# Row logits of both heads of a pair issued together on TensorE, in a macaron transformer block

### What does this kernel compute?

```python
qkv = (x @ Wqkv + bqkv)                       # 16 heads of width 8
std_logits = einsum('bhid,bhjd->bhij', q, k) * dh ** (-0.5)
lines_h = plucker_lines(x @ W1p, x @ W2p)     # 6 numbers a head and token
plucker_bias = einsum('bhic,bhjc->bhij', lines_h, lines_h @ J6.T)
logits = std_logits + plucker_bias * plucker_scale
attn = softmax(where(causal, -inf, logits))
out = (attn @ v) @ Wout + bout
```

### What was edited?

`row_logits` takes two banks at once and issues the matmuls of the two heads alternately; each bank is signalled at its own last matmul. The wait of `next_fills(2)` asks that all but one of the earlier fills were read. The small transpose of the maxima goes ahead of the third fill's matmuls instead of behind them. In each part (two of the former fills) the row logits of both heads come first, then the transposed logits, then the transposes of later pairs, then the values.

```diff
@@ -1139,30 +1139,33 @@
 
                 return slice(HP * hh, HP * (hh + 1))
 
-            def next_fill():
+            def next_fills(n):
+
                 nonlocal fills
-                if fills >= 3:
-                    pe.wait_ge(m_free, fills - 2)
-                fills += 1
-                return M[(fills - 1) % 3]
+                fills += n
+                if fills > 3:
+                    pe.wait_ge(m_free, fills - 3)
+                return [M[(fills - n + i) % 3] for i in range(n)]
 
             def maxima(a, m):
                 pe.wait_ge(m_free, FILLS * (a + 1))
                 return nc.tensor.transpose(m[0:2 * NT, 3 * P:], mx[:, a, :], ident[:])
 
-            def row_logits(a, part, hh):
-
-                m = next_fill()
-                for t in ((0, 1), (2,), (3,))[part]:
+            def row_logits(a, part):
+
+                banks, ts = next_fills(2), ((0, 1), (2,), (3,))[part]
+                if part == 1 and a:
+                    maxima(a - 1, banks[0])
+                for t in ts:
                     w = P * (t + 1)
                     o = P if t == 1 else 0
 
                     wide = max(w, 2 * P)
-                    last = nc.tensor.matmul(m[:, o:o + wide], qt[head(hh), a, P * t:P * (t + 1)], kt[head(hh), a, 0:wide],
-                                            start=True, stop=True)
-                if part == 1 and hh == 0 and a:
-                    last = maxima(a - 1, m)
-                last.then_inc(m_full, 1)
+                    for hh, m in enumerate(banks):
+                        last = nc.tensor.matmul(m[:, o:o + wide], qt[head(hh), a, P * t:P * (t + 1)],
+                                                kt[head(hh), a, 0:wide], start=True, stop=True)
+                        if t == ts[-1]:
+                            last.then_inc(m_full, 1)
 
             def logits(p, g):
 
@@ -1224,17 +1227,21 @@
             for s in range(NP):
                 turned_now = [(cat, a) for a in TURNED_IN.get(s, ()) for cat in (qcat, kcat)]
                 pe.wait_ge(t_free, 2 * (s + 1))
-                for i in range(6):
-                    row_logits(s, i // 2, i % 2)
-                    if turned_now and (s < 2 or i % 2 == 0):
-                        turn_pair(*turned_now.pop(0))
-                    if (s, i) in LOGITS:
-                        logits(*LOGITS[s, i])
-                    if (s, i) in VALUES:
-                        values(*VALUES[s, i])
+                for part in range(3):
+                    now = [(s, 2 * part), (s, 2 * part + 1)]
+                    row_logits(s, part)
+                    for i in now:
+                        if i in LOGITS:
+                            logits(*LOGITS[i])
+                    for _, i in now:
+                        if turned_now and (s < 2 or i % 2 == 0):
+                            turn_pair(*turned_now.pop(0))
+                    for i in now:
+                        if i in VALUES:
+                            values(*VALUES[i])
 
             logits(NP - 3, 2)
-            maxima(NP - 1, next_fill()).then_inc(m_full, 1)
+            maxima(NP - 1, next_fills(1)[0]).then_inc(m_full, 1)
             values(NG - 2, TILES[0])
             logits(NP - 2, 0)
             logits(NP - 2, 1)
```

### Where does the old version spend its time?

The page is one execution under the profiler, slowest core; times in us unless marked ns, Lnnn a source line. Parts: engine busy times, 40 slices in busy tenths (PEclk is TensorE's granted clock), DMA queues, the critical chain, the costliest instruction groups (busy, mean ns, idle before and its releaser), DMA issues.

```text
span 237.5 us, 3493 instructions; the slowest of 8 cores (234.3 to 237.5 us)
## 1 busy us (share of the span) xinstructions
PE 222.8 (94%) x1124; PEld 156.5 (66%) x1124; DVE 178.1 (75%) x464; ACT 129.6 (55%) x231; POOL 113.6 (48%) x126
## 2 busy tenths in 40 slices
PE   7499999999999869899999999999999999999994
PEld 2176888788788544766665544455678888888871
DVE  4457778988988967796699982383677898878664
ACT  2356574677476140464567868303657567766540
POOL 3105686889877420021013435200467587777650
PEclk9979999999999958999999999999999999999999
DMA  4995049963431300000000000000004980000001
GB/s 115 285 276 155 11 78 221 323 150 91 132 96 40 129 0 4 0 0 1 3 3 1 4 1 4 0 0 3 0 1 145 250 224 6 0 1 0 3 0 44
DMA packets 16386, 16.63 MB, mean 70 GB/s; under 512 B 1904, under 2 KB 10736, under 8 KB 16368
## 3 DMA queue, kind: packets, MB, share of 16 engines
q1 hardware_dynamic: 16096, 16.27, 25.2%
q10 hardware_dynamic: 272, 0.13, 0.2%
HBM read 16.07 MB, written 0.29 MB: 69 GB/s over the span
## 4 chain that ended last, share of the span: by engine, by line
PE 60%; DVE 20%; ACT 6%; issue 6%; DMA 3%; POOL 2%; SPq 1%; DVEq 0%; ACTq 0%
PE psum L994 13%; PE psum L995 13%; PE psum L996 12%; DVE shared L727 6%; PE psum L1161 5%; PE psum L1076 4%; PE psum L1202 4%; ACT shared L523 4%; PE psum L1131 3%; DMA w_raw<-in_L_ffn_w_down 3%; DVE w_lo L779 2%; PE psum L1179 2%; POOL qt L423 2%; DVE qt L735 2%; DVE xn L933 1%
## 5 line engine op out<-in xcount | busy, mean ns | idle before, releaser
L423 POOL TENSOR_TENSOR qt<-shared,qt 128x512 fp32r<-128x512 f32 x62 | 89.4, 1443 | 58.8 <-DVE qt L735 33.0
L727 DVE TENSOR_TENSOR shared<-psum,shared 128x512 f32<-128x512 f32 x62 | 42.6, 688 | 22.8 <-ACT shared L523 22.1
L530 ACT CAST qt<-shared 128x512 fp32r<-128x512 f32 x46 | 28.6, 621 | 42.2 <-DVE shared L727 42.2
L994 PE MATMUL psum<-xt_hi,w_hi 128*128 128x512 f32 x128 | 51.1, 399 | 0.0
L995 PE MATMUL psum<-xt_lo,w_hi 128*128 128x512 f32 x128 | 51.0, 398 | 0.0
L996 PE MATMUL psum<-xt_hi,w_lo 128*128 128x512 f32 x128 | 50.6, 395 | 0.0
L523 ACT ACTIVATE shared<-psum 128x512 f32<-128x512 f32 x62 | 36.8, 596 | 6.1 <-PE psum L996 5.2
L779 DVE TENSOR_TENSOR w_lo<-w_raw,w_hi 128x512 fp32r<-128x512 f32 x39 | 32.4, 832 | 0.0
L994 PE MATMUL psum<-qt,w_hi 128*128 128x512 f32 (+1 forms) x66 | 27.0, 409 | 4.1 <-POOL qt L423 4.0
L1076 PE MATMUL psum<-idle 128*128 128x512 bf16 x102 | 27.6, 418 | 1.2 <-DVE idle L845 1.2
L994 PEld LDWEIGHTS psum<-xt_hi,w_hi 128*128 128x128 f32 x128 | 24.3, 190 | 6.1 <-DVE shared L727 0.3
(11 more groups left out here) (161 smaller groups left out, 278.9 us busy)
## 6 DMA issues: line engine op xcount, KB each, us to landing
shared<-cw_dram SPq DMA_DIRECT2D x16, 256.0 KB, 6.7
w_raw<-in_L_ffn_w_gate SPq DMA_DIRECT2D x14, 256.0 KB, 3.8
w_raw<-in_L_ffn_w_up SPq DMA_DIRECT2D x14, 256.0 KB, 4.3
w_raw<-in_L_ffn_w_down SPq DMA_DIRECT2D x14, 256.0 KB, 5.3
qt<-mt SPq DMA_DIRECT2D x16, 2.0 KB
out<-x_sb SPq DMA_DIRECT2D x4, 64.0 KB, 1.6
shared<-in_L_attn_Wqkv SPq DMA_DIRECT2D x1, 192.0 KB, 4.3
bias<-in_L_attn_bqkv SPq DMA_DIRECT2D x1, 192.0 KB, 4.5
```

Of the source, the lines that this page charges most:

```text
L423: nc.gpsimd.tensor_tensor(h_lo[:, f, :], h_buf[:, f % 2, :], h_hi[:, f, :].bitcast(F32), ALU.subtract).then_inc(lo_done, 1)
L530: nc.scalar.copy(h_hi[:, f, :], h_buf[:, f % 2, :]).then_inc(hi_done, 1)
L727: nc.vector.tensor_tensor(h_buf[:, f % 2, :], U[buffer(n, f)], s_buf[:, f % 2, :], ALU.mult).then_inc(h_done, 1)
L994: nc.tensor.matmul(o, a_hi, b_hi, start=start, stop=False)
```

### How long did it take before?

| | us |
|---|---|
| median of 3 runs (lowest, highest) | 238.98 (238.95, 240.51) |
| the profiled execution's own time | 239.38 |
| span of its slowest core in the trace | 237.5 |
| TensorE matmul busy | 222.8 (94%) |
| VectorE busy | 178.1 (75%) |
| ScalarE busy | 129.6 (55%) |
| GpSimd busy | 113.6 (48%) |

### What was expected?

The prediction took TensorE to bound steps 0 and 1 and VectorE steps 2 and 3. Its terms, -1.5 + 0.6 - 0.3 + 0.2 = -1.0 us, gave 238.0 us, range 236.5 to 239.6.

### Did it help?

New time over old: 1.0088, so slower.

| | before | after |
|---|---|---|
| median, us (19 runs each, in turn on one chip) | 238.95 | 241.3 |
| ratio, with its 95% interval | | 1.0088 (1.0066 to 1.011) |
| the profiled execution's own time, us | 239.38 | 242.56 |
| span of its slowest core, us | 237.5 | 240.7 |

The changed kernel is 0.9% slower. Two of its 19 runs, one of them 262.9 us, were in a slower state in which cores of a die run at a lower clock; the ratio leaves them out. The profiled execution is the slowest of the other 17, so the trace shows a little more loss (242.56 us) than the median.

The account below looks back on a forecast made before the run.

Parts of the forecast that it names:

- The mean clock is full there: Between 108 and 143 us, where TensorE fills three PSUM banks and VectorE takes row maxima, the mean clock is full.
- Issued together, the row logits of a pair take 0.55 us instead of 0.8: Steps 0 and 1, bounded by TensorE: two heads' matmuls share the array, removing about 1.5 us over six parts.
- TensorE already waits 5.4 us for VectorE, and VectorE 3.5 us for row logits: Waits read from the profile before, cited ahead of putting the extra cost at 0.1 us a part.
- The wait for two of three banks: A pair's first fill waits one release more: 0.6 us lost in steps 2 and 3, 0.2 us in steps 4 to 7.
- Steps 4 to 7 gain 0.3 us: Values already stand between row logits and logits whose heads alternate, so 0.3 us was expected back from part 0.
- The sum of -1.0 us: Total of -1.5 + 0.6 - 0.3 + 0.2 us, carried to the end because the tail waits for the last maxima.
- The strongest way to the other side: 18 parts from step 2 each idle VectorE 0.25 us: 4.5 us back against 1.8 saved, 241.7 us; slower by over 1%: 0.09.

### Why was the prediction wrong?

The prediction was 238.0 us, with 236.5 to 239.6 as its range; 241.3 us was measured. The main cause of the slow-down is TensorE's clock: in the changed kernel TensorE stands idle in many short waits for VectorE, its clock falls to half on some of the cores, and the slowest core is the time. In the trace it fell on two of eight, which took 48.1 and 48.4 us for the stage of the change (from the first row logits to the transposes of the attention's output) instead of 45.4 us. Sixteen dummy matmuls in nine of those waits, nothing else changed, kept the clock up on all eight cores and brought the kernel to 0.9992 of the time before (0.9974 to 1.001), from 1.0088.

- *"The mean clock is full there"*: right of the kernel before, but taken as given for the kernel after. This is the step that failed, as it alone took the time out of the range: with the waits filled the clock stayed full, and the time was that of the kernel before. The sum was made of durations at full clock, while the change shortened TensorE's work and added waits, and the filled waits show that the clock hung on these here. The Trainium skill, in "TensorE: Matmul & The Clock Gate", section "A second HAM failure mode: psum-queue depth-cycling", describes a kernel in which TensorE idles briefly but often between groups of matmuls as it goes round the PSUM banks, and whose clock swings between its two levels. This trace agrees on core 4: three waits of 0.6 us, and then a clock of 0.58 where it had been 0.99. Core 0 had the same three waits and stayed at 1.00.
- *Issued together, the row logits of a pair take 0.55 us instead of 0.8, which saves 1.5 us in steps 0 and 1, all of it on the path*: the mechanism was right, the size too small. Two heads' row logits of 384 columns took 0.37 us, as one head's had, and the two groups of transposes behind them, now in one row, took 0.16 us less. With the pairs issued together in these two steps alone the stage shortened by 2.7 us on every core and the kernel took 0.9897 of the time before (0.9814 to 0.9979).
- *TensorE already waits 5.4 us for VectorE, and VectorE 3.5 us for row logits*: read too broadly. The 5.4 us are waits of weight loads, while matmuls ran on: between VectorE's first and last copy of a step's maxima, which spans steps 1 to 7, TensorE's matmuls stood still for only 0.7 us before, and for 5.4 us after. Of VectorE's 3.5 us only 1.0 us lay in this stretch. These rows were thus a poor guide to what a longer wait would cost.
- *The wait for two of three banks costs 0.6 us in steps 2 and 3, at 0.1 us a part, and 0.2 us later*: right for the first, too small in all. When each head waited for its own bank only, the same order took 1.6 us less from the first copy of maxima to the last: 0.6 us of it between the copies of steps 2 and 4, the other 0.9 us ahead of and behind them.
- *Steps 4 to 7 gain 0.3 us, since the heads alternate there anyway*: wrong in sign. With both fills of a part ahead of the transposed logits and the values, VectorE gets two fills at once and then runs dry behind them (0.61 us before one row maximum, even with each head waiting for its own bank only). This order costs 1.4 us against the old one from step 2 on, 1.0 us of it behind the copy of step 4.
- *The sum of -1.0 us*: on a core that kept its clock it is -2.7 + 1.4 + 1.6 = +0.3 us, and the stage went from 45.1 to 45.4 us. What is saved was put 1.2 us too low, what is lost from step 2 on 2.5 us too low (0.5 against 3.0 us). At full clock the time would have stayed in the range, with a stage 0.3 us longer and not 1.0 us shorter. The measured ratio too lies within the 1% that was called likeliest; with terms that missed one by one that is luck.
- *The strongest way to the other side, each part from step 2 on leaves VectorE 0.25 us idle, at 241.7 us*: the direction was right, the size not. From first to last copy the steps took 3.0 us longer than with the old order from step 2 on, against 4.5 us in that sentence, and with the larger saving this alone made only +0.3 us. That its 241.7 us lies near the measured time is a coincidence, as the clock made the rest.

The gain was of the kind of which the Trainium skill warns in "TensorEngine Tiling (Array Packing)", section "PSUM Bottleneck": matmuls on parts of the array speed up TensorE but not the engine that empties PSUM. The traces agree: with pairs only in the steps where TensorE bounded, the gain was kept (2.7 us), and with pairs also where VectorE was busy for 3.96 of 4.0 us, it turned into waits.

What stays open: which core loses its clock. Cores 0 and 4 of the changed kernel had the same waits and the same busy time (2.21 and 2.20 us from 124 to 128 us), and one fell. And with each head waiting for its own bank only, TensorE's records were busy for 3.8 of 4.0 us, and six of eight cores fell all the same, more briefly. That filling the waits kept the clock up here is shown; that waits of this length are what starts the fall in every kernel is not.

### What carries over to other kernels?

Ask of each stretch which engine bounds it before issuing an engine's work in larger groups: here pairs paid in the two steps that TensorE bounded (2.7 us), and the change cost as much (3.0 us) in the six where VectorE had set the pace. About half of that, 1.6 us, came from taking two of three buffers at once, which leaves the two engines less to overlap; the rest came from the order of the work between the fills. And on several cores a sum at full clock is not enough where TensorE loses work or gains waits: look at the granted clock of every core, since one core at half clock for a few microseconds sets the time (3.0 us here).

### What was not expected of the hardware?

Cores with the same program, the same waits and the same busy times differed in the granted clock. In the profiled execution of each kernel, two of eight fell in the stage of the change in the changed kernel (2.7 to 3.0 us each), six of eight, for 1.6 us each, with each head waiting for its own bank, seven of eight with the longer wait in the old order, and none in the kernel before and in those with the filled waits or with the pairs in two steps. One wait for one more semaphore count, in the kernel before, cost 4.6 us on a core at full clock and up to 10.6 us (55.8 against 45.1 us) on those that lost it.
